# Projecting the keys of two blocks as two 64-column tiles, with the projections placed anew and the rotation parts one slot later

### Which function is being tuned?

```python
xn = layernorm(x)
# attention
Q, K, V = heads(xn @ W_q), heads(xn @ W_k), heads(xn @ W_v)
Qr, Kr = rope(Q), rope(tile(K))
attn = merge(softmax(Qr @ Kr.T / 4) @ tile(V)) @ W_o
# mixture of experts
topk_logits, selected = top_k(xn @ Wr, 2)
probs = softmax(topk_logits)
for e in range(8):
    w_e = where(selected == e, probs, 0).sum(-1)
    out += ((clip(silu(xn @ Wg[e]), -7, 7) * (xn @ Wu[e])) @ Wd[e]) * w_e
return x + attn + out
```

### What does the change do?

The keys of blocks 0 and 1, and those of 2 and 3, are projected into one bank each, the second block's into partitions 64 to 127. The jobs get a new order, with two of them cut in halves: one around the counts, one around the turning of slot 0's rows. ScalarE's copies follow the new order. GpSimd's first cosine product waits for the one-hot rows. The first eight rotation parts move one slot later, and so does ScalarE's rounding of each part.

```diff
-        pj_ps = [[half_bank(i) for i in ((4, 5, 6) if k % 2 else (0, 1, 3))] for k in range(2 * B)]
+        pj_ps = {job: half_bank(i) for job, i in {(0, 0): 0, (0, 1): 1, (0, 2): 3, (2, 2): 6, (2, 0): 0, (2, 1): 1,
+                                                  (1, 0): 4, (1, 1): 5, (3, 0): 6, (3, 1): 1}.items()}
...
-        PART_SLOTS = (1, 3, 5, 7, 9, 11, 13, 15, 20, 24, 28, 32)
+        PART_SLOTS = (2, 4, 6, 8, 10, 12, 14, 16, 20, 24, 28, 32)
...
+        JOBS = [(0, 0), (0, 1), (0, 2), (2, 2), (2, 0), (2, 1), (1, 0), (1, 1), (3, 0), (3, 1)]
+        COPIES = [(0, 0), (0, 1), (0, 2), (1, 2), (2, 0), (2, 1), (2, 2), (3, 2), (1, 0), (1, 1), (3, 0), (3, 1)]
...
             pool.wait_ge(xn_stored, 16 * 2 * B)
+            pool.wait_ge(in_row_ready, 4)
             times_cos(0)
...
-                if t == 4:
+                if t == 5:
                     times_sin(1)
-                if t == 5:
+                if t == 6:
                     times_cos(2)
...
-            copy_projected(0)
+            for k, m in COPIES[0:4]:
+                copy_projected(k, m)
...
-            copy_projected(1)
+            for k, m in COPIES[4:8]:
+                copy_projected(k, m)
...
             take_weights(0)
-            copy_projected(2)
-            take_weights(1)
...
+            for k, m in COPIES[8:10]:
+                copy_projected(k, m)
             act.wait_ge(xt_ready, 1)
             act.activation(rows_t[0].rearrange("p c n -> p (c n)"), xt_ps[0],
                            ACT.Copy).then_inc(rows_t_ready, 1)
+            take_weights(1)
...
-                if t == 0:
+                if t == 1:
                     high_part(0)
                 if t == 2:
-                    copy_projected(BLOCKS - 1)
+                    for k, m in COPIES[10:12]:
+                        copy_projected(k, m)
...
-                if part_at(t) is not None and part_at(t) + AHEAD - 1 < NP:
-                    high_part(part_at(t) + AHEAD - 1)
+                if part_at(t - 1) is not None and part_at(t - 1) + AHEAD - 1 < NP:
+                    high_part(part_at(t - 1) + AHEAD - 1)
...
+            def project_block(k, m, chunks=range(C)):
+
+                freed = {(2, 0): (0, 0), (2, 1): (0, 1), (3, 0): (3, 2), (3, 1): (2, 1)}.get((k, m))
+                if freed is not None and chunks[0] == 0:
+                    pe.wait_ge(pj_copied, copied(*freed))
+                for c in chunks:
+                    if m < 2:
+                        last = mm(pj_ps[k, m], wqk[:, c, m * P:(m + 1) * P], xn_t[k][:, c, :],
                                   start=(c == 0), stop=(c == C - 1))
+                    else:
+                        for i in range(2):
+                            last = mm(pj_ps[k, m][KV * HD * i:KV * HD * (i + 1), :], wqk[:, c, m * P:m * P + KV * HD],
+                                      xn_t[k + i][:, c, :], start=(c == 0), stop=(c == C - 1), skip_group_check=True)
+                if chunks[-1] == C - 1:
                     last.then_inc(pj_ready, 1)

+            project_block(*JOBS[0])
+            project_block(*JOBS[1])
             pe.wait_ge(vr_taken, 4 * B)
-            queries_keys(0, [0, 1])
+            project_block(*JOBS[2], [0])
...
-            queries_keys(0, [2])
-            queries_keys(1)
-            queries_keys(2, [0])
+            project_block(*JOBS[2], [1])
+            for k, m in JOBS[3:7]:
+                project_block(k, m)
...
-            queries_keys(2, [1, 2])
-            queries_keys(2 * B - 1, [0])
+            for k, m in JOBS[7:9]:
+                project_block(k, m)
+            project_block(*JOBS[9], [0])
...
-                if t < 2:
-                    queries_keys(2 * B - 1, [t + 1])
...
-            pe.wait_ge(pj_copied, 3 * (2 * B - 1))
+            pe.wait_ge(pj_copied, copied(2, 0))
             to_columns(0, 0)
+            project_block(*JOBS[9], [1])
```

More of the change, by code:

```diff
@@ L328, in projected, with made, copied @@
             return rope_hi[k][:, :].bitcast(F32) if k < 2 else raw_k[k - 2]
+        JOBS = [(0, 0), (0, 1), (0, 2), (2, 2), (2, 0), (2, 1), (1, 0), (1, 1), (3, 0), (3, 1)]
+        COPIES = [(0, 0), (0, 1), (0, 2), (1, 2), (2, 0), (2, 1), (2, 2), (3, 2), (1, 0), (1, 1), (3, 0), (3, 1)]
+        def made(k, m):
+            return JOBS.index((k - k % 2 if m == 2 else k, m)) + 1
+        def copied(k, m):
+            return COPIES.index((k, m)) + 1
         def stored_before(q):
@@ L555, in times_cos @@
                 if not vector_cos(q):
-                    pool.wait_ge(pj_copied, 3 * k + m + 1)
+                    pool.wait_ge(pj_copied, copied(k, m))
                     if q >= NB:
@@ L675, in _, with copy_projected @@
             act.activation(gate_t[:, 1, :], gate_t[:, 0, :], ACT.Exp).then_inc(gate_exp, 1)
[L676 to L680, removed]
+            def copy_projected(k, m):
+                act.wait_ge(pj_ready, made(k, 2))
+                if m < 2:
+                    act.wait_ge(pj_ready, made(k, 1))
+                    act.activation(projected(k, m), pj_ps[k, m], ACT.Copy).then_inc(pj_copied, 1)
+                else:
+                    rows_k = slice(KV * HD * (k % 2), KV * HD * (k % 2 + 1))
+                    act.activation(projected(k, m)[0:KV * HD, :], pj_ps[k - k % 2, m][rows_k, :], ACT.Copy).then_inc(pj_copied, 1)
             expert_reg = act.alloc_register("act_expert")
@@ L923, in rope_swap @@
                     (k, m), n, rows_q = PARTS[q], q % NB, part_rows(q)
-                    dve.wait_ge(pj_copied, 3 * k + m + 1)
+                    dve.wait_ge(pj_copied, copied(k, m))
                     if q >= NB:
@@ L1141, in _ @@
                 last.then_inc(vr_ready, 1)
[L1143 to L1149, removed]
-                                  start=(c == 0), stop=(c == C - 1))
+            def project_block(k, m, chunks=range(C)):
[3 more added lines that the diff above has]
+                for c in chunks:
+                    if m < 2:
+                        last = mm(pj_ps[k, m], wqk[:, c, m * P:(m + 1) * P], xn_t[k][:, c, :],
+                                  start=(c == 0), stop=(c == C - 1))
+                    else:
+                        for i in range(2):
+                            last = mm(pj_ps[k, m][KV * HD * i:KV * HD * (i + 1), :], wqk[:, c, m * P:m * P + KV * HD],
+                                      xn_t[k + i][:, c, :], start=(c == 0), stop=(c == C - 1), skip_group_check=True)
+                if chunks[-1] == C - 1:
                     last.then_inc(pj_ready, 1)
+            project_block(*JOBS[0])
+            project_block(*JOBS[1])
             pe.wait_ge(vr_taken, 4 * B)
-            queries_keys(0, [0, 1])
+            project_block(*JOBS[2], [0])
             pe.wait_ge(choices_ready, 1)
@@ L1281, in _ @@
                     pe.wait_ge(stacks_padded, 5)
-                    pe.wait_ge(pj_copied, 3 * BLOCKS)
+                    pe.wait_ge(pj_copied, len(COPIES))
                     pe.wait_ge(ka_loaded[0], 128)
```

### What does the profiler show before the change?

The page is one execution under the profiler, slowest core; times in us unless marked ns, Lnnn a source line. Parts: engine busy times, 40 slices in busy tenths (PEclk is TensorE's granted clock), DMA queues, the critical chain, the costliest instruction groups (busy, mean ns, idle before and its releaser), DMA issues.

```text
span 522.7 us, 10888 instructions
## 1 busy us (share of the span) xinstructions
PE 505.3 (97%) x3904; PEld 275.4 (53%) x3904; DVE 367.4 (70%) x868; ACT 408.4 (78%) x551; POOL 172.4 (33%) x214
## 2 busy tenths in 40 slices
PE   8999899999999999999999999999999999999997
PEld 7835799888888643434434334333434343344433
DVE  4692667777876578778778777887887778874113
ACT  2635666666665699999999989999999999997772
POOL 4005666743421002142650426413444225400000
PEclk9999999999999999999999999999999999999999
DMA  8981366754573122123133023113223212001101
GB/s 286 371 277 55 81 187 197 230 157 152 162 190 94 63 76 69 41 72 83 36 90 91 23 72 119 37 41 103 63 61 86 80 33 70 22 3 33 41 30 61
DMA packets 41428, 52.76 MB, mean 101 GB/s; under 512 B 9792, under 2 KB 27584, under 8 KB 41376
## 3 DMA queue, kind: packets, MB, share of 16 engines
q1 hardware_dynamic: 29152, 34.36, 21.9%
q0 software_dynamic: 3408, 9.31, 6.9%
q10 hardware_dynamic: 8816, 8.40, 4.8%
HBM read 36.18 MB, written 15.60 MB: 99 GB/s over the span
## 4 chain that ended last, share of the span: by engine, by line
PE 91%; ACT 4%; DVE 2%; DMA 1%; issue 1%; ACTq 0%; DVEq 0%
PE bank L1312 25%; PE bank L1241 13%; PE bank L1302 11%; PE bank L1180 9%; PE bank L1197 8%; PE bank L1251 6%; PE bank L1149 4%; PE bank L1357 3%; PE bank L1298 3%; ACT xn_t L711 2%; PE bank L1233 2%; PE bank L1219 2%; PE bank L1190 2%; PE bank L1139 1%; DMA xs<-in_L_attn_x 1%
## 5 line engine op out<-in xcount | busy, mean ns | idle before, releaser
L755 ACT ACTIVATE big<-bank 128x1024 f32<-128x1024 f32 x256 | 249.9, 1024 | 12.7 <-PE bank L1302 11.0
L1312 PE MATMUL bank<-big,v_st 128*32 128x128 f32 (+2 forms) x1584 | 151.3, 454 | 0.0
L1302 PE MATMUL bank<-qs,kb 64*128 64x512 f32 x512 | 131.3, 418 | 0.9 <-ACT big L755 0.9
L955 DVE TENSOR_REDUCE mx<-bank 128x1 f32<-128x512 f32 x128 | 87.8, 686 | 45.1 <-PE bank L1182 30.3
L711 ACT ACTIVATE xn_t<-bank 128x512 f32<-128x512 f32 x128 | 76.6, 598 | 32.1 <-PE bank L1219 13.8
L960 DVE TENSOR_REDUCE mx<-bank 128x1 f32<-128x512 f32 x128 | 87.2, 681 | 14.0 <-PE bank L1190 7.9
L966 DVE CUSTOM_DVE_ANT_0 xn_t<-bank,xn_t 128x512 f32<-128x512 f32 x128 | 87.7, 685 | 2.0 <-PE bank L1197 0.6
L1302 PEld LDWEIGHTS bank<-qs,kb 64*128 64x128 f32 x512 | 62.6, 184 | 29.0 <-ACT big L755 20.8
L1241 PE MATMUL bank<-xn,work 128*128 128x128 f32 x624 | 76.1, 275 | 0.8 <-ACT xn L730 0.8
L1241 PEld LDWEIGHTS bank<-xn,work 128*128 128x128 f32 x624 | 72.8, 192 | 1.1 <-issue 1.0
L628 POOL TENSOR_TENSOR xn<-xn,rden 128x256 f32<-128x256 f32 x15 | 9.6, 637 | 168.6 <-DVE rden L1047 153.9
(11 more groups left out here) (145 smaller groups left out, 557.4 us busy)
## 6 DMA issues: line engine op xcount, KB each, us to landing
qs<-q_hl SPq DMA_DIRECT2D x64, 128.0 KB
rows_out<-xn ACTq DMA_DIRECT2D x37, 128.0 KB
ka<-k_hl SPq DMA_DIRECT2D x64, 64.0 KB
kb<-k_hl SPq DMA_DIRECT2D x64, 64.0 KB
xs<-in_L_attn_x SPq DMA_DIRECT2D x4, 512.0 KB, 6.9
big<-in_L_ffn_Wg SPq DMA_DIRECT2D x16, 128.0 KB, 5.9
big<-in_L_ffn_Wu SPq DMA_DIRECT2D x16, 128.0 KB, 6.0
big<-in_L_ffn_Wd SPq DMA_DIRECT2D x16, 128.0 KB, 6.1
```

The costliest lines, as they stand in the source:

```text
L755: act.activation(probs[kt % 2][:, 2 * j:2 * j + 2, :].rearrange("p r q -> p (r q)"), st_ps[j][:, :], ACT.Exp, scale=1.0 / math.sqrt(HD)).t ...
L955: nc.vector.reduce_max(mx[h][:, STEPS + k, 0:1], max_bank(v, i), axis=X_AXIS).then_inc(mx_taken, 1)
L1302: last = mm(out[i], kb[p][half[i], kt // QT, keys], qs[q][half[i], j, :], start=False, stop=True, skip_group_check=kt % QT > 0)
L1312: last = mm(o_ps[32 * r:32 * (r + 1), columns], v_st[p][:, key_block(kt), :], probs[kt % 2][:, r, columns], start=(kt == 0 and columns.sta ...
```

### What were the times without the change?

| | before |
|---|---|
| time, median of 3 runs | 526.06 us (524.58 to 527.96) |
| the profiled execution's own time | 524.48 us |
| its span | 522.7 us |
| TensorE busy | 505.3 us (97%) |
| ScalarE busy | 408.4 us (78%) |
| VectorE busy | 367.4 us (70%) |
| GpSimd busy | 172.4 us (33%) |
| chain that ended last: TensorE, ScalarE, VectorE, DMA | 91%, 4%, 2%, 1% |
| of it L1149, the projections | 4% |

### What was expected?

TensorE's own work and few gaps were taken to set the time between 25 and 62 us, with savings reaching the end. Terms 3.7 + 0.6 + 0.8 + 1.3 - 0.6 - 0.8 gave 5.0 us less: 521.1 us, range 517.8 to 525.0.

### Faster or slower?

Run time went down by 1.7%.

| | before | after |
|---|---|---|
| time, median of 10 runs | 524.66 us (523.04 to 530.26) | 516.36 us (515.61 to 518.06) |
| the profiled execution's own time | 524.48 us | 517.08 us |
| its span | 522.7 us | 515.0 us |
| TensorE busy | 505.3 us (97%) | 498.8 us (97%) |
| ScalarE, VectorE, GpSimd busy | 408.4, 367.4, 172.4 us | 409.1, 367.3, 173.4 us |

The ratio is 0.9832, with a 95% interval from 0.9801 to 0.9864: the kernel became 1.7% faster, some 8.8 us by the ratio and 8.3 by the medians. The ten runs of before hold the first three, whose median was 526.06 us; the median of all ten is 524.66.

A forecast was written before the change was run, and what follows sets the result against it.

The forecast's parts named there:

- The overlap of the keys: Key projections on TensorE: two blocks' 64-column tiles overlap, sixteen instructions take the time of eight, 3.7 us less.
- The first jobs no longer wait: Start of the projections: the first two query jobs stop waiting for VectorE's copies, removing a gap of 0.61 us.
- The half pair of keys put ahead of the counts: Ahead of the counts: delays them by only 0.3 us or so, more than returned by VectorE's shorter shift.
- VectorE's shift: Beside GpSimd's cosine product: 1.13 us before, should run shorter once that product waits for the first rows.
- The last half pair fills a gap of 0.80, a new gap of 0.6 opens: Around the first experts: 0.80 us gap filled; about 0.6 us opens where moved pieces had covered ScalarE's copy.
- The gap of 1.31 us behind a rounding goes: ScalarE's rounding waits for a 2.03 us VectorE sum; one slot later that sum is done in time, gaining 1.3 us.
- Less 0.8 us for split pairs and new small waits: Allowance in the sum: about 0.8 us lost to the split pairs and new small waits.
- The rival that was named: First shared score steps: later rotation collides, gathers lag on GpSimd, TensorE waits some 10 us more; about 532 us; slower 0.05.

### Why was the prediction wrong?

The kernel went from 524.66 to 516.36 us (ratio 0.9832, interval 0.9801 to 0.9864); foretold were 521.1 us in a range from 517.8 to 525.0, and a change within 1% as likelier (0.53) than a gain of more (0.42). The mechanisms were right in the main, but the sum came out too small: it took 0.8 us off for small losses, and 0.76 us of small gains were measured there.

The main cause of the gain is two things, and the first needs the second. The keys of two blocks, set on the two column halves of TensorE, run at once: with the same sixteen instructions on one half they took 7.16 us from start to start instead of 3.74, and the kernel 0.9908 of before instead of 0.9832. And the rotation one slot later keeps ScalarE from waiting: with it alone put back the kernel took 522.66 us, 0.997 of before with an interval to 1.0005, so most of the saved TensorE time turned into waits and a lower clock; the four of its ten executions whose mean granted clock stayed at 1.0 took 518.5 to 521.2 us. The rotation doesn't need the keys: moved alone in the kernel before, it brought a ratio of 0.9937.

**The overlap of the keys, foretold 3.7 us: right in sum, in part by luck.** The sixteen instructions went from 7.44 to 3.74 us. Of that 3.42 is overlap and 0.29 fewer changes of tile width, which the prediction's 0.467 us per instruction held without seeing them. Its evidence for the overlap, tiles of 32 columns whose durations add up to 719 us in 151.3 busy, proves too much: products that don't overlap last 0.59 us and start 0.43 us apart. The starts show it, 7 ns apart inside a pair.

**The first jobs no longer wait, foretold 0.6 us: nearly right.** They start 0.95 us earlier, 0.18 of which was there already in VectorE's step ahead of them (24.95 against 25.13 us). The half pair of keys put ahead of the counts, foretold to delay them by 0.3, delayed them by 0.09: they start at 28.67 instead of 28.76 us, 0.09 earlier, where VectorE's step was 0.18 earlier. VectorE's shift fell from 1.13 to 0.18 us once GpSimd's product waited. No run put this product back alone, but it is likely to matter: VectorE's last one-hot rows are done at 38.23 us and the list product takes them up at 38.50, so 0.95 us more would have cost some 0.7 there (an estimate).

**The last half pair fills a gap of 0.80, a new gap of 0.6 opens: right.** A gap of 0.47 us stands there now.

**The gap of 1.31 us behind a rounding goes: right, but its reason was told in halves.** The prediction had it that VectorE's sum, one slot later, would be done before ScalarE's rounding needs it. It is, though as slow as ever (2.03 before, 1.98 after, against 0.68 where no product of GpSimd runs beside it). The Trainium skill's page "SBUF — State Buffer", section "Who interferes with whom", says that a VectorE instruction with two inputs in SBUF contends with a GpSimd instruction that reads SBUF. The trace agrees: the 1.98 us are about the product's 1.28 and the sum's own 0.68 one behind the other, and the sum ends 0.55 us behind the product, though its recorded start is 0.15 us ahead. What the prediction took for one term was a condition: put back one slot earlier in the changed kernel, the roundings cost not 1.3 but 8.2 us by slot 16. TensorE stood still for 1.10 and 2.26 us, the granted clock then fell to 0.55 over a stretch of 3.5 us, most of it at 1.2 GHz, and the keys' load, issued at 92.46 instead of 84.31 us, kept it for 2.22 us more.

**Less 0.8 us for split pairs and new small waits: this step failed.** It was a guess with no row behind it, and the sign was wrong: 0.76 us were gained instead, 0.55 in the query instructions and 0.21 in the experts' own. Of the 0.55, 0.30 is the width of the tiles. In the kernel before keys and queries alternate, block by block, and around each change the distance between starts is longer than the 0.43 us that is the rule, as in these pairs of instructions:

```profile
30.66 1.02 PE L1149 MATMUL bank<-xn_t,wqk 128*64 128x512 f32 x2
31.09 1.22 PE L1149 MATMUL bank<-xn_t,wqk 128*64 128x512 f32 x2
31.61 1.12 PE L1149 MATMUL bank<-xn_t,wqk 128*128 128x512 f32 x2
32.15 1.02 PE L1149 MATMUL bank<-xn_t,wqk 128*128 128x512 f32 x2
```

The starts lie 0.43, 0.52 and 0.53 us apart. With one query job set between the two key jobs, the same work took 0.35 us more. The Trainium skill's page "TensorEngine Tiling (Array Packing)", section "Key Properties", says that a change of the tiling mode drains TensorE; the trace agrees so far as each change costs time, this 0.35 us for one and its return. Another 0.15 of the 0.55 is the step ahead of the counts, 0.58 us before, where they began 0.11 us behind VectorE's last choice, and 0.10 the first instruction behind the gap of 0.61 us. The 0.21 are in the main the slow steps at the edges of the gap of 1.31 us: a gap is counted from the modelled end of the instruction ahead, and the steps on both sides of it are some 0.2 us longer than others in all.

**What was left out.** The shift also took 0.34 us of small gaps out of slots 13 to 16, and 0.24 came behind that, for which no run shows a cause. With the rotation alone moved in the kernel before, the time fell by 3.1 us (ratio 0.9937, interval 0.9916 to 0.9959) where the trace gives some 1.8, and the scatter shrank from 4.6 to 0.7 us.

By the terms, 5.0 us were foretold and 7.64 traced; 1.56 of the difference is the failed step. Of the rest of the miss 1.4 us is the start of the sum: 526.06 us, the median of three runs, where ten gave 524.66. The last 0.7 us lie between the traces and the medians: the traced execution of after took 517.08 us, 0.72 above its median. The rival that was named, the later rotation colliding with the first score steps, did not come about; what scattered was the old place, by 4.6 us in the kernel before and 6.7 with the rotation put back.

### What carries over to other kernels?

Narrow tiles paid twice here: set on different column halves they run at once (3.42 us), and set one behind the other they save changes of width (0.59 us in all). Where work is taken off the engine that sets the time, look at which waits of its neighbours had been hidden behind that work, and move those too, or the gain turns into idle time. An allowance in a sum needs a row as much as a gain does.

### What did the runs show of the hardware that was not expected?

The overlap of the two 64-column float32 tiles of a pair was foretold, and it is whole: the two blocks' instructions start 7 ns apart in the trace, and a pair takes 0.43 us inside a row of pairs, as one instruction alone does. What was not foretold is that going from tiles of one width to the other costs time: 0.35 us for one more change to 64 columns and back.

With the rotation put back, TensorE had 0.74 us of work from 54 to 57 us, and the granted clock fell to 0.55 in the next 3.5 us although no single gap was longer than 2.26 us; sixteen products took 3.35 instead of 1.95 us. Of the ten executions of that kernel, the four that ran at a mean clock of 1.0 took 518.5 to 521.2 us, and the six with 0.993 or 0.997 took 522.6 to 525.1.
